# Path layer two in three products of rounded parts, with the low parts made by GpSimd

**Profile.** One profiled execution on the slowest core, in us unless ns is written; L12 is line 12 of the kernel. 1 busy time (PEld: TensorE's weight loads), 2 busy tenths in 40 slices (PEclk: granted clock), 3 DMA queues, 4 the chain that ended last, 5 costly groups with the idle time before them and its releaser, 6 DMA issues.

```text
span 76.1 us, 1033 instructions; the slowest of 8 cores (73.3 to 76.1 us)
## 1 busy us (share of the span) xinstructions
PE 68.7 (90%) x340; PEld 53.4 (70%) x340; DVE 48.8 (64%) x152; ACT 22.7 (30%) x38; POOL 9.8 (13%) x18
## 2 busy tenths in 40 slices
PE   3993199999999999999999999999999999999920
PEld 1330189999889745894946448878888888999900
DVE  4340982459095998299053773639899949989470
ACT  0340335573859595332608433000200000000000
POOL 0030299300000000000000003002100303004000
PEclk9999857999999999999999999999999999999999
DMA  0884049999920000000000000000000000004444
GB/s 11 253 176 143 6 140 402 285 294 260 309 84 0 0 9 0 0 0 0 0 0 0 0 0 9 0 0 0 0 0 0 0 0 0 0 0 144 135 148 138
DMA packets 3223, 5.61 MB, mean 74 GB/s; under 512 B 457, under 2 KB 2706, under 8 KB 3090
## 3 DMA queue, kind: packets, MB, share of 16 engines
q1 hardware_dynamic: 2498, 4.94, 21.2%
q10 hardware_dynamic: 720, 0.60, 2.7%
HBM read 4.49 MB, written 1.05 MB: 73 GB/s over the span
## 4 chain that ended last, share of the span: by engine, by line
PE 82%; DMA 8%; DVE 2%; ACTq 1%; DVEq 1%; ACT 1%; issue 1%
PE ps_bank L855 23%; PE ps_bank L895 23%; PE ps_bank L833 9%; DMA x_sb<-x 8%; PE ps_bank L796 6%; PE ps_bank L945 5%; PE ps_bank L821 3%; PE ps_bank L803 2%; PE ps_bank L869 2%; PE ps_bank L961 1%; PE ps_bank L956 1%; DVE x_sb L677 1%; PE ps_bank L913 1%; PE ps_bank L1007 1%; PE ps_bank L971 1%; PE ps_bank L930 1%
## 5 line engine op out<-in xcount | busy, mean ns | idle before, releaser
L855 PE MATMUL ps_bank<-xm,w_sb 128*128 128x256 f32 (+1 forms) x60 | 18.8, 453 | 0.0
L895 PE MATMUL ps_bank<-w_sb,hm 128*128 128x256 f32 (+1 forms) x80 | 17.7, 380 | 0.0
L895 PEld LDWEIGHTS ps_bank<-w_sb,hm 128*128 128x128 f32 (+1 forms) x80 | 15.1, 190 | 2.1
L855 PEld LDWEIGHTS ps_bank<-xm,w_sb 128*128 128x128 f32 x60 | 10.9, 190 | 4.7 <-issue 3.8
L833 PE MATMUL ps_bank<-xn 128*128 128x257 f32 (+1 forms) x32 | 7.2, 382 | 2.8 <-ACT xn L316 2.8
L833 PEld LDWEIGHTS ps_bank<-xn 128*128 128x128 f32 x32 | 6.0, 225 | 4.1 <-ACT xn L316 3.3
L530 DVE SCALAR_TENSOR_TENSOR hm<-chosen,late_sb,ps_bank 128x512 f32<-128x512 bf16 (+1 forms) x10 | 7.1, 740 | 1.6 <-ACT ps_bank L348 1.6
L348 ACT ACTIVATE ps_bank<-ps_bank,early_sb 128x512 f32<-128x512 f32 (+1 forms) x10 | 6.4, 652 | 4.2 <-PE ps_bank L855 4.1
L1014 PE MATMUL ps_bank<-warm 128*128 128x512 bf16 x13 | 5.2, 584 | 1.2 <-DVE warm L696 1.2
L290 POOL TENSOR_TENSOR z_rstd<-z_var,minus_half 128x2 f32<-128x2 f32 x4 | 3.4, 858 | 19.3 <-DVE z_var L664 19.3
L476 DVE SCALAR_TENSOR_TENSOR xm<-xnT,early_sb,xm 128x256 f32<-128x256 f32 (+1 forms) x6 | 3.3, 570 | 3.9 <-ACT xm L329 3.9
(11 more groups left out here) (111 smaller groups left out, 93.4 us busy)
## 6 DMA issues: line engine op xcount, KB each, us to landing
attn_w_sb<-attn_w SPq DMA_DIRECT2D x1, 1280.0 KB, 9.4
late_sb<-late SPq DMA_DIRECT2D x1, 768.0 KB, 11.2
out<-x_sb SPq DMA_DIRECT2D x3, 256.0 KB, 2.9
w_sb<-w SPq DMA_DIRECT2D x1, 640.0 KB, 4.8
x_sb<-x ACTq DMA_DIRECT2D x4, 128.0 KB, 5.9
x_sb<-x SPq DMA_DIRECT2D x4, 128.0 KB, 3.7
w_sb<-w SPq DMA_DIRECT2D x1, 512.0 KB
out<-x_sb SPq DMA_DIRECT2D x2, 128.0 KB, 1.8
```

The lines of the kernel that those rows point to most:

```text
L855: last = mm(ps_h[n][:, toks], w1_sb[:, c, chunk(j)], xm[:, c, GT * g + PT * first:GT * g + PT * (first + pairs)], start=(c == 0), stop=(c ...
L895: last = mm(ps, hm[0:r, g, j, toks], w2_sb[0:r, j, :], start=(j == 0), stop=(j == LAST))
```

**Old kernel.**

- time, median of 3 runs: 78.61 us (78.07 to 78.88)
- profiled execution: 77.91 us; span of its slowest core 76.1 us
- busy: PE, PEld: 68.7 us (90%), 53.4 us (70%)
- busy: DVE, ACT, POOL: 48.8 us (64%), 22.7 us (30%), 9.8 us (13%)
- TensorE's waits: 1.2 us before the warm-up, 2.8 us before the first matmul on xn
- granted TensorE clock, 0-10 / 10-20 / after 20 us: 0.95 / 0.87 / 1.00
- warm-up matmuls (13): 1.17 to 6.36 us
- last matmul ends: 71.9 us
- last addition, VectorE: ends at 73.8 us

**Reference program.**

```python
xn = layernorm(x)
# attention without softmax, 32 heads of 8
q, k, v = split(xn @ Wqkv_w.T + Wqkv_b)
ctx = einsum('bhts,bshd->bthd', einsum('bthd,bshd->bhts', q, k), v)
attn = groupnorm_per_head(ctx, gn_w, gn_b) @ out_w.T + out_b
# path layer: nine paths of width 64, one chosen for each token
xm = mix_kernel[0]*shift_right(xn) + mix_kernel[1]*xn + mix_kernel[2]*shift_left(xn)
h = einsum('bsd,pdm->bspm', xm, W1) + b1
paths = einsum('bspm,pmd->bspd', h, W2) + b2
idx = argmax(tanh(xm @ Wo1 + bo1) @ Wo2 + bo2)
ffn = layernorm(xn + paths[idx]) * gamma + beta
out = x + attn + ffn
```

**Patch.**

`ffn` no longer multiplies in f32. ScalarE rounds each masked block to fp32r (`hidden_high`) and the weights too (`w2_high`), GpSimd subtracts to get the low parts (`hidden_low`, `w2_low`), and `ffn` adds three products for each of four blocks and two for the last, whose 64 free rows hold a second pair of parts. `hm` is one buffer for both groups of tokens, so the second group's masks wait for the first group's low parts. b2 is put into the rows of `w2_hi` by VectorE. The small constants (`early`) are loaded by GpSimd's queue instead of ScalarE's, each tile of x has its own semaphore, w2 comes in one transfer, the warm-up has 19 matmuls, and the lists of the engines are put in another order.

```diff
-WARM = 13
+WARM = 19
...
+        w2_hi = sb("w2_hi", [P, NJ, D], F32R)
+        w2_lo = sb("w2_lo", [P, LAST, D], F32R)
+        w2_last = sb("w2_last", [P, D], F32R)
...
-        hm = sb("hm", [P, GROUPS, NJ, GT])
+        hm = sb("hm", [P, NJ, GT])
+        hm_hi = [sb(f"hm_hi{g}", [P, NJ, GT], F32R) for g in range(GROUPS)]
+        hm_lo = [sb(f"hm_lo{g}", [P, NJ, GT], F32R) for g in range(GROUPS)]
...
-        x_in = [sem(f"x_in{p}") for p in range(PAIRS)]
+        x_in = [sem(f"x_in{t}") for t in range(TILES)]
...
             for p in range(PAIRS):
-                sp.dma_start(x_sb[:, 2 * p, :], x_dram[p][:, 0, :]).then_inc(x_in[p], 16)
-            sp.wait_ge(x_in[2], 32)
+                sp.dma_start(x_sb[:, 2 * p, :], x_dram[p][:, 0, :]).then_inc(x_in[2 * p], 16)
+            sp.wait_ge(x_in[5], 16)
             sp.dma_start(w1_sb[:, :, :], w1).then_inc(w1_in, 16)
             sp.dma_start(late_sb[:, 0:HEAD], late[:, 0:HEAD]).then_inc(route_in, 16)
             sp.dma_start(attn_w_sb[:, :, :], attn_w).then_inc(attn_w_in, 16)
-            sp.dma_start(late_sb[:, HEAD:], late[:, HEAD:B2]).then_inc(late_in, 16)
-            sp.dma_start(w2_sb[DM:RK, LAST, :], late[DM:RK, B2:B2 + D]).then_inc(w2_in, 16)
-            sp.dma_start(w2_sb[0:DM, LAST, :], w2[0:DM, LAST, :]).then_inc(w2_in, 16)
-            sp.dma_start(w2_sb[:, 0:LAST, :], w2[:, 0:LAST, :]).then_inc(w2_in, 16)
+            sp.dma_start(late_sb[:, HEAD:], late[:, HEAD:]).then_inc(late_in, 16)
+            sp.dma_start(w2_sb[:, :, :], w2).then_inc(w2_in, 16)
...
+            def hidden_low(m):
+
+                g, j = ORDER[m]
+                r = DM if j == LAST else P
+                pool.wait_ge(hm_hi_ready, m + 1)
+                nc.gpsimd.tensor_tensor(hm_lo[g][0:r, j, :], hm[0:r, j, :], hm_hi[g][0:r, j, :].bitcast(F32),
+                                        ALU.subtract).then_inc(hm_lo_ready, 1)
+
+            def w2_low(j):
+                pool.wait_ge(w2_hi_ready, 1)
+                nc.gpsimd.tensor_tensor(w2_lo[:, j, :], w2_sb[:, j, :], w2_hi[:, j, :].bitcast(F32),
+                                        ALU.subtract).then_inc(w2_lo_ready, 1)
...
+            pool.dma_start(early_sb[:, :], early).then_inc(early_in, 16)
             pool.wait_ge(half_made, 1)
             x_pow(0)
+            normalise_odd(0)
             x_pow(1)
-            normalise_odd(0)
             normalise_odd(1)
             x_pow(2)
             x_pow(3)
             normalise_odd(2)
             normalise_odd(3)
             normalise_last()
+            w2_low(0)
+            w2_low(1)
+            w2_low(2)
+            w2_low(3)
+            hidden_low(0)
+            hidden_low(1)
+            hidden_low(2)
+            hidden_low(3)
             head_pow()
+            hidden_low(4)
+            hidden_low(5)
+            hidden_low(6)
+            hidden_low(7)
             z_pow(0)
+            hidden_low(8)
+            hidden_low(9)
             z_pow(1)
             z_pow(2)
             z_pow(3)
...
+            def w2_high():
+                act.wait_ge(w2_in, 16)
+                nc.scalar.activation(w2_hi[:, 0:LAST, :], w2_sb[:, 0:LAST, :], ACT.Copy)
+                nc.scalar.activation(w2_hi[0:DM, LAST, :], w2_sb[0:DM, LAST, :], ACT.Copy)
+                nc.scalar.activation(w2_last[:, :], w2_sb[:, LAST, :], ACT.Copy).then_inc(w2_hi_ready, 1)
+
+            def hidden_high(m):
+                g, j = ORDER[m]
+                r = DM if j == LAST else P
+                act.wait_ge(masked, m + 1)
+                if j == LAST:
+                    nc.scalar.activation(hm_lo[g][DM:P, j, :], hm[0:DM, j, :], ACT.Copy)
+                nc.scalar.activation(hm_hi[g][0:r, j, :], hm[0:r, j, :], ACT.Copy).then_inc(hm_hi_ready, 1)
...
             def load_inputs():
                 for p in range(PAIRS):
-                    act.dma_start(x_sb[:, 2 * p + 1, :], x_dram[p][:, 1, :]).then_inc(x_in[p], 16)
-                    if p == 0:
-                        act.dma_start(early_sb[:, :], early).then_inc(early_in, 16)
+                    act.dma_start(x_sb[:, 2 * p + 1, :], x_dram[p][:, 1, :]).then_inc(x_in[2 * p + 1], 16)
...
             load_table()
             normalise_even(0)
             normalise_even(1)
-            normalise_even(2)
             transposed(0)
             center(0, 0, 1)
+            normalise_even(2)
             center(0, 1, 1)
             transposed(1)
             center(1, 0, 1)
             center(1, 1, 1)
             transposed(2)
+            transposed(3)
+            attention_high(0)
+            center(2, 0, 2)
+            center(2, 1, 2)
+            router(0)
             token_rows()
-            transposed(3)
-            center(2, 0, 2)
-            router(0)
-            center(2, 1, 2)
-            gram_lower()
-            attention_high(0)
             bias(0)
             bias(1)
+            bias(2)
+            bias(3)
+            gram_lower()
             choices(0)
-            bias(2)
+            w2_high()
+            bias(4)
+            copy_queries_values()
+            hidden_high(0)
+            hidden_high(1)
+            router(1)
+            bias(5)
+            query_products()
             attention_high(1)
-            copy_queries_values()
-            bias(3)
-            bias(4)
-            query_products()
-            router(1)
-            turned_map()
+            hidden_high(2)
             choices(1)
-            bias(5)
+            hidden_high(3)
             bias(6)
+            hidden_high(4)
             bias(7)
             bias(8)
+            turned_map()
+            hidden_high(5)
+            hidden_high(6)
+            hidden_high(7)
             bias(9)
+            hidden_high(8)
+            hidden_high(9)
             output_matrix()
...
-            def x_statistics(p):
-                dve.wait_ge(x_in[p], 32)
-                for t in (2 * p, 2 * p + 1):
-                    last = nc.vector.bn_stats(x_stats[:, t, :], x_sb[:, t, :])
-                after["x", p] = done(last)
+            def x_statistics(t):
+                dve.wait_ge(x_in[t], 16)
+                after["x", t] = done(nc.vector.bn_stats(x_stats[:, t, :], x_sb[:, t, :]))
...
-                dve.wait_ge(dve_done, after["x", p])
+                dve.wait_ge(dve_done, max(after["x", 2 * p], after["x", 2 * p + 1]))
...
-                nc.vector.tensor_scalar(hm[DM:RK, g, LAST, :], chosen[DM:RK, g, :], feature_rank[DM:RK, LAST:NJ],
+                nc.vector.tensor_scalar(hm_hi[g][DM:P, LAST, :], chosen[DM:P, g, :], feature_rank[DM:P, LAST:NJ],
                                         None, ALU.is_equal).then_inc(path_rows_ready, 1)
+
+            def path_biases():
+
+                dve.wait_ge(late_in, 16)
+                hi, lo = slice(DM, RK), slice(RL, RL + E)
+                dve.wait_ge(rows_cleared, 1)
+                for r in (hi, lo):
+                    last = nc.vector.tensor_copy(w2_hi[r, LAST, :], b2[r, :])
+                link(last)
+                nc.vector.tensor_tensor(w2_hi[lo, LAST, :], b2[lo, :], w2_hi[lo, LAST, :].bitcast(F32),
+                                        ALU.subtract).then_inc(path_bias_ready, 1)
+
+            def w2_last_low():
+
+                dve.wait_ge(w2_hi_ready, 1)
+                nc.vector.tensor_tensor(w2_last[DM:P, :], w2_sb[DM:P, LAST, :], w2_last[DM:P, :].bitcast(F32),
...
-                nc.vector.scalar_tensor_tensor(hm[0:r, g, j, :], chosen[0:r, g, :], feature_rank[0:r, j:j + 1],
+                if g == 1:
+                    dve.wait_ge(hm_lo_ready, m - NJ + 1)
+                nc.vector.scalar_tensor_tensor(hm[0:r, j, :], chosen[0:r, g, :], feature_rank[0:r, j:j + 1],
                                                ps_h[m][0:r, :], ALU.is_equal, ALU.mult).then_inc(masked, 1)
...
-                nc.vector.memset(router_h[0:DM, :, :], 0.0).then_inc(rows_cleared, 1)
+                nc.vector.memset(router_h[0:DM, :, :], 0.0)
+                nc.vector.memset(w2_hi[DM:P, LAST, :].bitcast(F32), 0.0).then_inc(rows_cleared, 1)
...
             clear_edges()
             clear_rows()
             x_statistics(0)
+            x_statistics(1)
             x_variance(0)
-            x_statistics(1)
+            x_statistics(2)
+            x_statistics(3)
             x_offset(0)
             x_variance(1)
-            x_statistics(2)
+            x_statistics(4)
+            x_statistics(5)
             x_offset(1)
+            x_statistics(6)
             x_variance(2)
-            x_statistics(3)
+            x_statistics(7)
             x_variance(3)
             x_offset(2)
+            identity()
             x_offset(3)
             mix_left(0, 0, 1)
             mix_left(0, 1, 1)
+            mix_left(1, 0, 1)
             mix_right(0, 0, 1)
             mix_right(0, 1, 1)
-            identity()
-            token_sum()
-            mix_left(1, 0, 1)
             mix_left(1, 1, 1)
             mix_right(1, 0, 1)
```

(122 more changed lines are left out.)

**Effect.** New time over old: 0.908, so faster.

The changed kernel takes 71.38 us (71.29 to 71.47, 4 runs) against 78.73 us of the kernel before (78.07 to 78.88, 4 runs): the ratio is 0.908, 95% interval 0.9025 to 0.9136, so 7.3 us less. The forecast was 73.6 us with a range of 72.2 to 75.8: the direction was right, and the time lies 0.8 us under the range.

The account below looks back on a forecast made before the run. The prediction took TensorE to bound the kernel: 78.6 - 4.3 (second path layer) - 1.7 (head) + 1.0 (new gaps) = 73.6 us, range 72.2 to 75.8.

Parts of the forecast that it names:

- second path layer: TensorE's ffn products: eight tiles of 14 rounded products, 13.1 us in all instead of 17.4, 4.3 us less.
- the head: TensorE's start: most of 1.6 us lost to the lower granted clock comes back; 1.7 us less taken.
- new gaps: TensorE's waits: rounding and low parts now stand before ffn, attention copies queue behind rounding; 1 us allowed.
- The rates: Side engines: ScalarE some 9 us for rounding; GpSimd about 1.2 us per low part, 3 us for weights.
- The constants' place in the queue: Loads at the start: constants no longer go ahead of x on ScalarE's queue; no separate size given.
- six more warm-up matmuls: TensorE's start: they end near 7.5 us and bring back most of the 1.6 us lost to the clock.
- The fallback that the forecast named: Slow GpSimd subtraction delays both ffn groups 3 us each, first transpose 1.5 us late; about 80 us; slower 0.06.

**Why the forecast had the direction right and the size wrong.**

The main cause of the 7.3 us: 4.0 us come from the second path layer, whose f32 products became rounded ones, and 3.3 us from the rest of the change, in the main from the head. The whole change with the layer in f32 took 75.35 us, against 71.38 with it and 78.62 for the kernel before. Two terms of the forecast failed: the 1.0 us added for new gaps, where the runs showed none, and the 1.7 us taken off for the head, where they showed 3.3.

- **Second path layer, forecast 4.3 us: nearly right.** The forecast took f32 products at 0.217 us for each instruction, two for each product, and fp32r products at 0.117. Measured: a tile takes 1.65 us where 1.64 was forecast, the layer 13.2 us instead of 17.4 in the chain of waits, and 4.0 us of the time.
- **New gaps, forecast 1.0 us: they did not come.** The forecast gave the rounding on ScalarE and the low parts on GpSimd a microsecond of new waits. From the first product of the first layer to the first product of the second, TensorE takes 28.82 us with them and 28.83 us in the kernel without them. The rates were right (GpSimd 1.27 us for 128x512, forecast 1.2); what was not done was to follow the lists to the places where the results are needed. There GpSimd is 1.5 us early for the first group and 1.0 us for the second, for the second only because the first pair of attention tiles, 1.64 us, now stands before its products.
- **Head, forecast 1.7 us: mis-sized, it gave 3.3.** The forecast read one core's chain of waits: 1.6 us of products at the lower granted clock, almost nothing for an earlier start. Three things bear on it.
  - The clock was priced nearly right, the earlier start was missed. In the two profiled executions the first product of the second path layer comes 2.61 us earlier (43.55 instead of 46.16 us). Of this the start of TensorE's work gives 0.83 (8.38 instead of 9.21), and the clock 1.9: the first eight gram products and four transposes take 1.76 us together instead of 3.62.
  - The sum began from the median, 78.6 us, but took its pieces from an execution of 77.91 us, in which the slowest core had lost less. That is the other 0.7 us. In eight of thirteen other executions of the same kernel the slowest core was at 0.945 to 0.951, with a span of 77.1 to 77.8 us instead of 76.1.
  - The constants' place in the queue was given only a passing remark. It moves the whole head: the second tile on ScalarE's queue lies behind 73 KB of constants, VectorE's list waits for that tile before it finishes the first pair, and TensorE waits for that. With the constants put back there, and the longer warm-up kept, the changed kernel took 72.4 us, 1.0 us more, with the clock kept on every core; its first product of the first path layer came 0.85 us later. On the kernel before, moving that load alone gave 2.6 us.
- **The reason given for the clock, six more warm-up matmuls: not needed once x is early.** With 13 instead of 19 the changed kernel took 71.35 us, against 71.38. The early x had already shortened the idle time; on the slowest core of the changed kernel the warm-up even ends last, at 8.38 us, and the first transpose waits for it. Where x is late the warm-up does matter: with the constants back on ScalarE's queue the kernel took 72.4 us with 19 and 73.8 with 13. The kernel before with 19 took 76.6 and 76.7 us in the two executions in which every core kept its clock, and 78.0 and 78.5 in the two in which one core lost it. Earlier x and longer warm-up are two ways to the same clock, and their gains do not add.

The list of cores of the kernel before bears the price of the clock out, if cores are compared that start at about the same time. Core 2 (mean granted clock 0.965) and core 4 (1.000): first gram product, and first product of the first path layer.

```profile
8.06 0.92 PE L833 MATMUL ps_bank<-xn 128*128 128x257 f32 x4 [1.75 <-ACT xn L316]
16.92 0.87 PE ps_bank L855 x4
```
```profile
7.88 0.92 PE L833 MATMUL ps_bank<-xn 128*128 128x257 f32 x4 [1.00 <-ACT xn L316]
15.17 0.86 PE ps_bank L855 x4
```

They begin 0.18 us apart and are 1.75 apart behind the gram products: 1.6 us for the clock. The slowest core began 1.33 us later than core 4, so its longer span (76.1 us against 73.7) is in good part a later start.

The fallback that the forecast named, low parts that hold up the products of both groups, did not happen in any run.

What stays open: with both the queue and the warm-up taken back the changed kernel took 73.8 us, so these two account for some 2.0 to 2.4 of the 3.3 us (by the ratios to the kernel before, and by the times). The rest, about 1 us, belongs to the semaphores by tile and the new lists together; they were not taken apart.

The Trainium skill, "DMA: Bandwidth & Descriptors", section "Issuing engines are not separate DMA queues", says that starting DMAs from several engines saves only the sequencer's time to start them. That time was 0.46 us here, and the move was worth 1.0 us by the earlier start alone, 2.6 us with the clock in the kernel before; the measurement decides. The same page, "Queues, rings and completion order", says that a DMA engine takes the work of one queue in its order, and takes turns between the queues. The trace agrees in its effect: the tile behind the constants was waited for until 7.40 us on one core, and not at all with the constants on another queue.

**What to carry to other kernels.**

Where all cores run the same program and the slowest counts, read the list of cores first: two cores that start at about the same time and differ in their granted clock show what the clock costs, and a core that starts later shows what the start costs. Take the pieces of a sum from an execution near the median that the sum begins from. Put loads that nothing needs soon on another queue than the tiles that the first work waits for, and do not let an in-order list wait for tile four before it finishes tiles one and two. Before you allow time for new work on side engines, compare where it is done with where it is needed; if it is early there in the order that you are going to run, allow nothing.

**What the runs showed of the hardware that was not expected.**

- The length of the idle time alone did not decide whether the clock fell. In one execution (13 warm-up matmuls, constants ahead of x) core 5 lost it after 2.2 us of idle TensorE, and core 7 kept it through 3.8 us. In the chain of waits of core 7 the eight gram products behind that wait run at full speed:

```profile
9.28 0.63 PE ps_bank L905 x4
9.90 1.31 PE ps_bank L917 x8
```

- The granted clock reads 1.00 in the first 6 us of every core of the kernel before, while its first warm-up matmuls start 0.43 us apart, about twice the step of the last ones: a first stretch at half speed does not stand in that column. How long it lasts differs: the 13 warm-up matmuls took from 4.28 to 5.73 us on the eight cores of one execution.
